# A two-stage graph network on one core: the two mean layers sum gathered rows inside the transposed tile, with weights in the one-hot matrix

## The chip, the core and the metric

The kernel runs on one NeuronCore of a Trainium2 chip. The metric is the device time of one execution, in microseconds (us), here the median of three runs. A core has five engines that run their own instruction streams and meet at semaphores: TensorE (PE in the profile; its weight loads are listed apart as PEld), VectorE (DVE), ScalarE (ACT), GpSimd (POOL) and SyncE (SP), which here only issues DMAs.

## What is computed

The input is a table `x` of 50,000 rows of 256 float32 numbers and 25,000 edges (`src`, `dst`). A first block (called A below) updates the rows with gated edge messages. Then two mean layers follow, B and C in the names of the program. Cut to what matters:

```python
def _gnn_layer(x, row, col, W, b, g, beta):
    agg = jax.ops.segment_sum(x[col], row, num_segments=n)
    deg = jax.ops.segment_sum(jnp.ones((row.shape[0],), x.dtype), row, num_segments=n)
    deg = jnp.maximum(deg, 1.0)[:, None]
    h = (x + agg / deg) @ W.T + b
    mu = jnp.mean(h, axis=-1, keepdims=True)
    var = jnp.mean(jnp.square(h - mu), axis=-1, keepdims=True)
    hn = (h - mu) * jax.lax.rsqrt(var + EPS) * g + beta
    return jax.nn.silu(hn)
...
h = jnp.maximum(_layernorm(x, axis=-1), 0.0)
x = x + gnn(h)          # layer B, then layer C, then the residual
```

## The kernel before

The rows are taken in 196 pairs of 128-row tiles (`K` = 196). Edges were sorted into slots earlier, one slot of 128 lanes for each tile: `row_of` holds, for each tile and lane, the table row to gather, and `lane_of` the lane of the tile to which that row is added. The mean is subtracted from the weights and biases beforehand, so a layer needs no mean of its own, only the sum of squares.

`mean_block` is one layer. Each engine runs its own loop over the pairs, six pairs to a turn (`run_steps`), with a fixed delay in pairs (the number in front of each function in the list) so that stages of different pairs overlap. Within one engine the order is fixed. For one pair k the stages are:

- SP (`load`, `store`, in C also `load_residual`): 256 KB of own rows into a ring of six buffers `hb`, the result out of another; in C also 256 KB of `xb`.
- POOL (`copy_rows`, `gather`): copies two columns of `row_of` (L1386), a small anchor multiply on `tick` (L80), then two indirect gathers (L1397), one for each tile, into a ring of six `nb`.
- DVE `one_hot` (L1499) makes for each tile a 128x128 matrix that is 1 where a lane belongs to a row.
- PE `aggregate`: `agg = hot^T nb` (L1418, 256 columns for each tile); in B two more products with a column of ones give the degree (L1416). DVE raises it to 1 and inverts it (L1507, L1512).
- DVE `mean` (L1523): `hm = agg * rdeg + hb`. PE `turn` (L1428): four transposes of `hm`. ACT `ht_out` (L1476): copies the transposed pair to SBUF.
- PE `layer`: for each tile the bias as a product with ones (L1439) and two products with the weights (L1441). DVE `by_gain` (L1533): `u = z * g`. ACT `square` (L1468): squares with a running sum.
- Every third pair ACT `root` (L1456) takes the square roots of the last six sums and DVE `invert` (L1542) their reciprocals. DVE `scale` (L1553), ACT `silu` (L1486), in C DVE `residual` (L1563), then the store.

A float32 product is two matmul rows in the trace. Block A (`gated_block`) already has, for its own rows, a form in which the transposed rows and the summed rows meet in one PSUM bank (L1064 transposes, L1066 products of 128 columns) and a bias that ACT writes into PSUM (L1170) ahead of products (L1098) that add to it.

Of the kernel before, what the change touches and what calls it, by code (L numbers as in the profile page):

```python
# [14 lines left out]
P = 128  # L15
D = 256
# [3 lines left out]
SC = 10  # L20
# [69 lines left out]
def program(nc, x, src, dst, attr, ew1, eb1, ew2, eb2, lew, leb, w1, b1, ln_g, ln_b, w2, b2,  # L90
# [23 lines left out]
    with whole:  # L114
        def keep(name, shape, dt):
# [7 lines left out]
        bias3 = {n: keep(n + "_3", [P, D], BF16) for n in ("b1", "bb0", "bb1")}  # L123
# [3 lines left out]
                for n in ("g0", "beta0", "g1", "beta1", "b2")}  # L127
        lane_of = {side: keep(f"lane_of_{side}", [P, NT], F32) for side in ("dst", "src")}
        row_of = {side: keep(f"row_of_{side}", [P, NT], I32) for side in ("dst", "src")}
        rdeg = keep("rdeg", [P, NT], F32)  # L130
# [19 lines left out]
        with edges:  # L150
            def ek(name, shape, dt):
# [22 lines left out]
        mean_block(nc, "B", N, PAIRS, TAIL, iota, ident, ones16, eps, w_sb["wt0"], bias3["bb0"],  # L174
                   wide["g0"], wide["beta0"], lane_of["src"], row_of["src"], rdeg, h2_rows, rows[0:MR + N, :], None, y_rows, banks)
        name_rows_of_y(nc, MR, N, row_of["src"])
        crowded_tiles(nc, "C", "src", EC, crowd, iota, lane_of, row_of, rows, N, banks)
        mean_block(nc, "C", N, PAIRS, TAIL, iota, ident, ones16, eps, w_sb["wt1"], bias3["bb1"],
                   wide["g1"], wide["beta1"], lane_of["src"], row_of["src"], rdeg, y_rows, rows, x1_rows, out, banks)


def load_and_prepare(nc, dims, e, iota, ident, ones16, eps, w_sb, bias3, lng_sb, lnb_sb, wide, slots, a):
# [3 lines left out]
    with own:  # L186
# [3 lines left out]
        def sem(name):  # L190
# [3 lines left out]
        names = ("b1", "bb0", "bb1")  # L194
# [31 lines left out]
                 for n, j in (("g0", 0), ("g0", 1), ("beta0", 0), ("g1", 0), ("g1", 1), ("beta1", 0),  # L226
                              ("b2", 0), ("b2", 1))]
# [4 lines left out]
        centred_biases = [(raw[n][:, :], n) for n in ("bb0", "bb1")]  # L232
# [1048 lines left out]
def mean_block(nc, name, N, K, TAIL, iota, ident, ones16, eps, w, bias, g_wide, b_wide, lane_of, row_of, rdeg,  # L1281
               own_rows, table, residual_rows, result, banks):
# [4 lines left out]
    U = 6  # L1287
    last_layer = residual_rows is not None
    own = Phase(nc)
    with own:  # L1290
# [8 lines left out]
        hb = ring("hb", 6, [P, 512])  # L1299
        nb = ring("nb", 6, [P, 2, D])  # L1300
        rows_now = ring("rows_now", 6, [P, 2], I32)
        hot = ring("hot", 2, [P, 2, P])
        hm = ring("hm", 2, [P, 512])
        ht = ring("ht", 2, [P, 2, 2, P])
        tick = sb("tick", [P, 2])
        squares = ring("squares", 2, [P, 512])

        ss = ring("ss", 2, [P, 6])
        sd = ring("sd", 2, [P, 6])
        rs = ring("rs", 2, [P, 6])  # L1310
        u = ring("u", 6, [P, 512])
        v = ring("v", 2, [P, 512])
        y = ring("y", 6, [P, 512])
        dg = ring("dg", 2, [P, 2])
        if last_layer:
            xb = ring("xb", 6, [P, 512])
            res = ring("res", 6, [P, 512])
        agg_ps, ht_ps, z_ps, deg_ps = banks[0:2], banks[2:4], banks[4:6], banks[6:8]

        h_in = [sem(f"h_in{m}") for m in range(6)]  # L1320
        nb_in = [sem(f"nb_in{m}") for m in range(6)]
        stored = [sem(f"stored{m}") for m in range(6)]
        cleared = sem("cleared")
        rows_copied = sem("rows_copied")
        hot_made = sem("hot_made")
        agg_done = sem("agg_done")
        deg_raised = sem("deg_raised")
        rdeg_ready = sem("rdeg_ready")
        hm_ready = sem("hm_ready")
        ht_done = sem("ht_done")  # L1330
        ht_ready = sem("ht_ready")
        z_done = sem("z_done")
        ss_set = sem("ss_set")
        ss_done = sem("ss_done")
        sd_done = sem("sd_done")
# [4 lines left out]
        if last_layer:  # L1340
            x_in = [sem(f"x_in{m}") for m in range(6)]
            res_ready = sem("res_ready")

        with nc.Block() as block:
            @block.sync
            def _(sp):
                def load(i, c):
                    k = U * i + c
                    wait(sp, hm_ready, k - 5)
                    full = not (isinstance(k, int) and k == K - 1)  # L1350
                    lanes = P if full else TAIL
                    sp.dma_start(hb[c % 6][0:lanes, :], pair_rows(own_rows, k) if full else last_rows(own_rows, k, lanes)).then_inc(h_in[c % 6], 16)

                def load_residual(i, c):
                    k = U * i + c
                    wait(sp, res_ready, k - 5)
                    full = not (isinstance(k, int) and k == K - 1)
                    lanes = P if full else TAIL
                    sp.dma_start(xb[c % 6][0:lanes, :],
                                 pair_rows(residual_rows, k) if full else last_rows(residual_rows, k, lanes)).then_inc(x_in[c % 6], 16)  # L1360

                def store(i, c):
                    k = U * i + c
                    full = not (isinstance(k, int) and k == K - 1)
                    lanes = P if full else TAIL
                    sp.wait_ge(res_ready if last_layer else y_ready, k + 1)
                    b = res if last_layer else y
                    sp.dma_start(pair_rows(result, k) if full else last_rows(result, k, lanes),
                                 b[c % 6][0:lanes, :]).then_inc(stored[c % 6], 16)

                if last_layer:
                    run_steps(sp, K, U, [(0, load), (9, load_residual), (15, store)])
                else:
                    run_steps(sp, K, U, [(0, load), (14, store)])
                for m in range(6):
                    sp.wait_ge(stored[m], 16 * ((K - m + 5) // 6))

            @block.gpsimd
            def _(pool):
                pool.memset(tick[:, :], 0.0).then_inc(cleared, 1)  # L1380
                pool.wait_ge(cleared, 1)

                def copy_rows(i, c):
                    k = U * i + c
                    wait(pool, nb_in[c % 6], 32 * (i + c // 6))
                    pool.tensor_copy(rows_now[c % 6][:, :], row_of[:, bass.ds(2 * k, 2)]).then_inc(rows_copied, 1)  # L1386

                def gather(i, c):
                    k = U * i + c
                    wait(pool, agg_done, k - 5)  # L1390
                    pool.wait_ge(rows_copied, k + 1)  # L1391
                    if isinstance(k, int) and k < 6:
                        pool.memset(nb[c][:, :, :], 0.0).then_inc(cleared, 1)
                        pool.wait_ge(cleared, k + 2)
                    anchor_on_pool(pool, tick)
                    for j in range(2):
                        pool.indirect_dma_start(  # L1397
                            out=nb[c % 6][:, j, :], out_offset=None, in_=table,
                            in_offset=bass.IndirectOffsetOnAxis(ap=rows_now[c % 6][:, j:j + 1], axis=0),
                            bounds_check=table.shape[0] - 1, oob_is_err=False).then_inc(nb_in[c % 6], 16)  # L1400

                run_steps(pool, K, U, [(0, copy_rows), (0, gather)])

            @block.tensor
            def _(pe):
                def aggregate(i, c):
                    k = U * i + c
                    pe.wait_ge(hot_made, k + 1)
                    pe.wait_ge(nb_in[c % 6], 32 * (i + c // 6 + 1))
                    wait(pe, hm_ready, k - 1)  # L1410
                    if not last_layer:
                        wait(pe, deg_raised, k - 1)

                        halves = hot[c % 2][:, :, :].bitcast(BF16).rearrange("p j (n w) -> p j n w", w=2)
                        for j in range(2):
                            pe.matmul(deg_ps[c % 2][:, 2 * j:2 * j + 1], halves[:, j, :, 1], ones16[:, 0:1], start=True, stop=True)  # L1416
                    for j in range(2):
                        last = pe.matmul(agg_ps[c % 2][:, j * D:(j + 1) * D], hot[c % 2][:, j, :], nb[c % 6][:, j, :],  # L1418
                                         start=True, stop=True)
                    last.then_inc(agg_done, 1)  # L1420

                def turn(i, c):
                    k = U * i + c
                    pe.wait_ge(hm_ready, k + 1)
                    wait(pe, ht_ready, k - 1)
                    for f in range(2):
                        for j in range(2):
                            last = pe.matmul(ht_ps[c % 2][:, (2 * f + j) * P:(2 * f + j + 1) * P],  # L1428
                                             hm[c % 2][:, j * D + f * P:j * D + (f + 1) * P], ident[:, :],
                                             is_transpose=True, start=True, stop=True)  # L1430
                    last.then_inc(ht_done, 1)

                def layer(i, c):
                    k = U * i + c
                    pe.wait_ge(ht_ready, k + 1)
                    wait(pe, ss_done, k - 1)
                    for j in range(2):
                        part = z_ps[c % 2][:, j * D:(j + 1) * D]
# [5 lines left out]
                run_steps(pe, K, U, [(1, aggregate), (3, turn), (5, layer)])  # L1444

            @block.scalar
            def _(act):
                def root(i, c):

                    k = U * i + c  # L1450
                    if c % 3 != 2 and not (isinstance(k, int) and k == K - 1):
                        return
                    group = (U // 3) * i + c // 3
                    wait(act, rs_done, group - 1)
                    act.wait_ge(ss_done, k + 1)
# [140 lines left out]
```

## Time and profile before

| what | value |
|---|---|
| median of 3 runs | 3287.86 us (3284.8 to 3288.72) |
| span of the profiled execution, first to last instruction | 3281.0 us |
| PE, DVE, ACT, POOL busy, share of the span | 88%, 79%, 73%, 69% |
| layer B, first to last instruction of its loop | about 1821 to 2523 us |
| layer C | about 2530 to 3281 us |

The span is what the trace accounts for; the profiled execution has no listed time beside it, and the 6.9 us up to the median are taken as what lies around the span. Busy shares are means over stages with different limits, so each stage is to be read by itself.

### The profile page before, as it was taken

The numbers are of one execution on the slowest core, as the hardware profiler recorded it, in microseconds if no ns is written. First come the engines' busy times: TensorE is split into PE (matmuls) and PEld (weight loads), VectorE is DVE, ScalarE is ACT, GpSimd is POOL, SyncE is SP. The second block draws the span as 40 slices with busy tenths as digits, with TensorE's granted clock in tenths as the row PEclk, the third lists the DMA queues.
The fourth block names the chain that finished last, engine by engine and source line by source line (L and its number), as shares of the span: only waits on it lengthen the run. The fifth ranks groups of instructions, "written<-read, shape, count | busy, mean of one in ns | idle before, by whom it ended". The sixth has DMA issues, their size and how long they took to land. (4 is left out here: it accounts for less than half of the span.)

```text
span 3281.0 us, 74224 instructions
## 1 busy us (share of the span) xinstructions
PE 2882.6 (88%) x15684; PEld 2288.5 (70%) x15684; DVE 2596.0 (79%) x9105; ACT 2379.8 (73%) x5401; POOL 2254.3 (69%) x3396
## 2 busy tenths in 40 slices
PE   3767666499999999999998699999996899999997
PEld 1333333288888888888887588888885777777775
DVE  4767777578888888888887488888886788889888
ACT  1434444378888888888888388888886677777777
POOL 4777777576666666666663577777774777777774
PEclk9777877699999999999999799999998999999999
DMA  3222222334444444454444366666664688888886
GB/s 89 78 84 95 92 90 90 111 118 159 158 159 162 160 158 158 158 163 160 157 157 137 117 191 193 192 192 191 192 191 134 207 251 250 250 249 255 252 247 203
DMA packets 315743, 545.49 MB, mean 166 GB/s; under 512 B 80575, under 2 KB 83560, under 8 KB 315523
## 3 DMA queue, kind: packets, MB, share of 16 engines
q1 hardware_dynamic: 233696, 438.90, 40.9%
q0 software_dynamic: 78400, 103.22, 11.7%
q10 hardware_dynamic: 3554, 2.45, 0.3%
q14 instruction: 73, 0.60, 0.1%
q8 instruction: 20, 0.33, 0.0%
HBM read 389.78 MB, written 231.70 MB: 189 GB/s over the span
## 5 line engine op out<-in xcount | busy, mean ns | idle before, releaser
L1397 POOL DMA_INDIRECT C_nb<-rows,C_rows_now x392 | 429.1, 1095 | 145.9 <-issue 138.6
L1037 POOL DMA_INDIRECT mb<-rows,rows_now x392 | 407.5, 1040 | 175.9 <-issue 175.0
L1397 POOL DMA_INDIRECT B_nb<-rows,B_rows_now x392 | 401.8, 1025 | 157.7 <-issue 157.4
L1441 PE MATMUL bank<-wt_sb,C_ht 128*128 128x256 f32 x1568 | 395.6, 382 | 0.0
L1078 PE MATMUL bank<-w_sb,ht 128*128 128x256 f32 x1568 | 394.6, 381 | 0.0
L1441 PE MATMUL bank<-wt_sb,B_ht 128*128 128x256 f32 x1568 | 392.8, 380 | 0.0
L1098 PE MATMUL bank<-w_sb,r 128*128 128x256 f32 x1568 | 371.1, 380 | 3.0 <-ACT r L1159 3.0
L1098 PEld LDWEIGHTS bank<-w_sb,r 128*128 128x128 f32 x1568 | 283.0, 190 | 33.9 <-ACT r L1159 3.5
L1441 PEld LDWEIGHTS bank<-wt_sb,C_ht 128*128 128x128 f32 x1568 | 269.3, 192 | 46.3 <-issue 0.6
L1078 PEld LDWEIGHTS bank<-w_sb,ht 128*128 128x128 f32 x1568 | 268.4, 191 | 45.9 <-issue 0.3
L1441 PEld LDWEIGHTS bank<-wt_sb,B_ht 128*128 128x128 f32 x1568 | 267.3, 190 | 45.5
L1418 PE MATMUL bank<-C_nb,C_hot 128*128 128x256 f32 x784 | 213.0, 395 | 80.9 <-DMA C_nb<-rows,C_rows_now 55.8
L1135 ACT ACTIVATE z<-bank,nm,rs 128x256 f32<-128x256 f32 x392 | 200.2, 561 | 106.7 <-DVE nm L1243 106.2
L1066 PE MATMUL bank<-hotA,mb 128*128 128x128 f32 x1568 | 272.7, 276 | 0.0
L1476 ACT ACTIVATE C_ht<-bank 128x512 f32<-128x512 f32 x196 | 117.1, 597 | 194.4 <-PE bank L1441 167.6
L516 POOL DMA_INDIRECT xg<-in_x_dram,row_now x196 | 203.7, 1039 | 73.8 <-issue 73.4
L1043 POOL DMA_INDIRECT slots_src<-entry_nowA,place_nowA x196 | 201.3, 1027 | 76.7 <-issue 58.1
L1066 PEld LDWEIGHTS bank<-hotA,mb 128*128 128x128 f32 x1568 | 238.1, 192 | 5.0
L498 POOL DMA_INDIRECT slots_dst<-entry_now_dst,place_now_dst x196 | 202.4, 1033 | 53.5 <-issue 53.2
L1418 PEld LDWEIGHTS bank<-C_nb,C_hot 128*128 128x128 f32 x784 | 139.8, 191 | 139.1 <-issue 109.1
L569 PE MATMUL bank<-hot_dst,rest 128*128 128x392 bf16 x196 | 83.9, 428 | 173.5 <-DVE picked_dst L650 173.5
L1476 ACT ACTIVATE B_ht<-bank 128x512 f32<-128x512 f32 x196 | 117.1, 598 | 161.0 <-PE bank L1441 115.3
(211 smaller groups left out, 8260.0 us busy)
## 6 DMA issues: line engine op xcount, KB each, us to landing
xb<-in_x_dram SPq DMA_DIRECT2D x195, 256.0 KB
x_rows<-x1b SPq DMA_DIRECT2D x195, 256.0 KB
rows<-h2b SPq DMA_DIRECT2D x195, 256.0 KB
B_hb<-rows SPq DMA_DIRECT2D x195, 256.0 KB
rows<-B_y SPq DMA_DIRECT2D x195, 256.0 KB
C_hb<-rows SPq DMA_DIRECT2D x195, 256.0 KB
C_xb<-x_rows SPq DMA_DIRECT2D x195, 256.0 KB, 3.6
out_dram<-C_res SPq DMA_DIRECT2D x195, 256.0 KB
```

Source lines behind the costliest of these rows:

```text
L498: pool.indirect_dma_start(out=slots, out_offset=bass.IndirectOffsetOnAxis(ap=place_now[c % 2][:, u:u + 1], axis=0), in_=entry_now[c % 2][: ...
L516: pool.indirect_dma_start(out=xg[c % 6][:, u, :], out_offset=None, in_=x, in_offset=bass.IndirectOffsetOnAxis(ap=row_now[c % 6][:, u:u + 1 ...
L1037: pool.indirect_dma_start(out=mb[c % 8][:, j, :], out_offset=None, in_=msg_rows, in_offset=bass.IndirectOffsetOnAxis(ap=rows_now[c % 8][:, ...
L1043: pool.indirect_dma_start(out=slots, out_offset=bass.IndirectOffsetOnAxis(ap=place_now[c % 4][:, 0:1], axis=0), in_=entry_now[c % 4][:, :] ...
L1066: last = pe.matmul(to, mb[c % 8][:, j, f * P:(f + 1) * P], hot[c % 2][:, j, :], start=False, stop=True)
L1078: last = pe.matmul(part, ht[c % 2][:, f, j, :], w_sb["w1"][:, f, :], start=False, stop=(f == 1))
L1098: last = pe.matmul(o_ps[c % 2][:, j * D:(j + 1) * D], r[c % 2][:, f, j, :], w_sb["w2"][:, f, :], start=False, stop=True, skip_group_check= ...
L1135: last = act.activation(to[:, j * D:(j + 1) * D], of[:, j * D:(j + 1) * D], func, bias=nm[s % 2][:, m:m + 1], scale=rs[s % 2][:, m:m + 1])
L1397: pool.indirect_dma_start(out=nb[c % 6][:, j, :], out_offset=None, in_=table, in_offset=bass.IndirectOffsetOnAxis(ap=rows_now[c % 6][:, j: ...
L1418: last = pe.matmul(agg_ps[c % 2][:, j * D:(j + 1) * D], hot[c % 2][:, j, :], nb[c % 6][:, j, :], start=True, stop=True)
L1441: last = pe.matmul(part, ht[c % 2][:, f, j, :], w[:, f, :], start=False, stop=(f == 1))
L1476: act.activation(ht[c % 2][:, :, :, :].rearrange("p f j n -> p (f j n)"), ht_ps[c % 2][:, :], ACT.Copy).then_inc(ht_ready, 1)
```

## The change

The mean layers are rewritten; A is untouched. What it does:

- **PE.** Own rows `hb` are transposed straight into PSUM (L1460 of the new kernel), and the gathered rows are added there by products of 128 columns whose moving operand is the one-hot matrix (L1462). The four transposes of `hm`, the aggregation of 256 columns, the two bias products and in B the two degree products are gone. The result banks `z_ps` and transposed banks `ht_ps` become rings of three.
- **DVE.** `mean` is gone; `one_hot` multiplies by 1/degree in the same instruction (`weight`). In B the degree comes from a new `degree`: the tile's lanes, broadcast to all partitions from a new DRAM table `lane_rows`, are compared with each lane and summed; every third pair `weigh` inverts six of them.
- **ACT.** `root` is gone; `put_bias` copies the bias, kept for all partitions (`bb0`, `bb1` in `wide`), into the PSUM bank that `layer` adds to. `square` scales by 0.0625, so that its sum is the mean square.
- **POOL.** No copy of rows and no anchor: the gathers take their offsets from `row_of` itself, in straight code without a loop. Every third pair POOL adds `EPS` to six mean squares and raises them to the power -0.5.
- **SP.** In B one more load for each pair, `load_lanes` (two table rows of 256 bytes, read for every partition).
- **New phase** `lanes_in_rows` ahead of B writes `lane_rows`: four transposes, copies, DMAs. The setup loads four more 128 KB tiles of bias and splits two biases less.
- **Delays.** `layer` follows the sum by one pair (two before), `by_gain` stands three steps behind `one_hot` (six before), `scale` seven (ten before).

On TensorE, in the middle of layer B, one pair before (hot, nb, hm, ht are the tiles named above, bb_3 the bias):

```order
L1416 MATMUL bank<-ones,B_hot 128x1 x2
L1418 MATMUL bank<-B_nb,B_hot 128x256 x2
L1428 MATMUL bank<-ident,B_hm 128x128 x4
L1439 MATMUL bank<-bb_3,ones 128x256
L1441 MATMUL bank<-wt_sb,B_ht 128x256 x2
```

and one pair after:

```order
L1460 MATMUL bank<-ident,B_hb 128x128
L1462 MATMUL bank<-B_hot,B_nb 128x128
L1460 MATMUL bank<-ident,B_hb 128x128
L1462 MATMUL bank<-B_hot,B_nb 128x128
L1460 MATMUL bank<-ident,B_hb 128x128
L1462 MATMUL bank<-B_hot,B_nb 128x128
L1460 MATMUL bank<-ident,B_hb 128x128
L1462 MATMUL bank<-B_hot,B_nb 128x128
L1472 MATMUL bank<-wt_sb,B_ht 128x256 x4
```

Before, the last two rows stand twice for a pair. After, sums and transposes alternate and the four products of the layer follow each other with nothing between.

On GpSimd, in the middle of layer C, one pair and the start of the next before:

```order
L1397 DMA C_nb2<-rows,C_rows_now2 128x256 x2
L1386 ISA
L1386 COPY C_rows_now3<-row_of_src 128x2
L87 REGISTER_ALU
L1391 REGISTER_ALU
L80 TENSOR_TENSOR C_tick<-C_tick 128x1
L1397 DMA C_nb3<-rows,C_rows_now3 128x256 x2
```

and three pairs after (var and rs are the mean squares and the powers, six at a time):

```order
L1445 TENSOR_SCALAR C_var1<-C_ss1 128x6
L1447 TENSOR_TENSOR C_rs1<-C_var1,C_power 128x6
L1436 DMA C_nb0<-rows,row_of_src 128x256 x2
L1436 DMA C_nb1<-rows,row_of_src 128x256 x2
L1436 DMA C_nb2<-rows,row_of_src 128x256 x2
L1445 TENSOR_SCALAR C_var0<-C_ss0 128x6
L1447 TENSOR_TENSOR C_rs0<-C_var0,C_power 128x6
```

The copy and the anchor of every pair are gone, and two new operations stand behind every sixth gather.

The core of the diff:

```diff
+                for k in range(K + AFTER):
+                    if k < K:
+                        wait(pool, ht_done, k - R + 1)
+                        for j in range(2):
+                            pool.indirect_dma_start(
+                                out=nb[k % R][:, j, :], out_offset=None, in_=table,
+                                in_offset=bass.IndirectOffsetOnAxis(ap=row_of[:, 2 * k + j:2 * k + j + 1], axis=0),
+                                bounds_check=table.shape[0] - 1, oob_is_err=False).then_inc(nb_in[k % R], 16)
+                    p = k - AFTER
+                    if p >= 0 and (p % 3 == 2 or p == K - 1):
+                        g = p // 3
+                        pool.wait_ge(ss_done, p + 1)
+                        wait(pool, v_ready, 3 * (g - 1))
+                        pool.tensor_scalar(var[g % 2][:, :], ss[g % 2][:, :], EPS, None, ALU.add).then_inc(var_done, 1)
+                        pool.wait_ge(var_done, g + 1)
+                        pool.tensor_tensor(rs[g % 2][:, :], var[g % 2][:, :], power[:, :], ALU.pow).then_inc(rs_done, 1)
...
+                            pe.matmul(to, hb[c % R][:, j * D + f * P:j * D + (f + 1) * P], ident[:, :],
+                                      is_transpose=True, start=True, stop=False)
+                            last = pe.matmul(to, nb[c % R][:, j, f * P:(f + 1) * P], hot[c % 2][:, j, :],
+                                             start=False, stop=True)
...
-                        pe.matmul(part, ones16[:, :], bias[:, :], start=True, stop=False)
                         for f in range(2):
-                            last = pe.matmul(part, ht[c % 2][:, f, j, :], w[:, f, :], start=False, stop=(f == 1))
+                            last = pe.matmul(z_ps[c % 3][:, j * D:(j + 1) * D], ht[c % 2][:, f, j, :], w[:, f, :],
+                                             start=False, stop=True, skip_group_check=True)
...
+                def put_bias(i, c):
+                    k = U * i + c
+                    wait(act, ss_done, k - 2)
+                    act.activation(z_ps[c % 3][:, :], bias_wide[:, :], ACT.Copy).then_inc(biased, 1)
...
+                def load_lanes(i, c):
+                    k = U * i + c
+                    wait(sp, deg_done, k - R + 3)
+                    sp.dma_start(lanes[c % R][:, :],
+                                 lane_rows[bass.ds(2 * k, 2), :].rearrange("a b -> (a b)").partition_broadcast(P)).then_inc(lanes_in[c % R], 16)
...
+                        last = dve.tensor_scalar(same[2 * (c % 2) + j][:, :], lanes[c % R][:, j * P:(j + 1) * P],
+                                                 lane_of[:, bass.ds(2 * k + j, 1)], 0.0, ALU.is_equal, ALU.add,
+                                                 accum_out=deg[c // 3 % 2][:, m:m + 1])
...
+                        last = dve.tensor_scalar(hot[c % 2][:, j, :], iota[:, 0:P], lane_of[:, bass.ds(2 * k + j, 1)],
+                                                 weight[:, bass.ds(2 * k + j, 1)], ALU.is_equal, ALU.mult)
...
+                run_steps(act, K, U, [(1, ht_out), (0, put_bias), (7, silu), (2, square)])
...
+                if last_layer:
+                    run_steps(dve, K, U, [(3, by_gain), (9, residual), (7, scale), (0, one_hot)])
+                else:
+                    run_steps(dve, K, U, [(7, by_gain), (11, scale), (0, degree), (1, weigh), (4, one_hot)])
```

## Rows read from the trace of the kernel before

**Rows 1.** Stretches inside B and C, gathers alone: count, clock, DMA share, GB/s.

```profile
1900.00:2400.00 500.00, 298.76 (x292) 1.00 0.63 192
2650.00:3150.00 500.00, 297.89 (x273) 1.00 0.81 251
```

**Rows 2.** Groups on GpSimd from 2600 to 3200 us, in C, costliest first.

```profile
L1397 POOL DMA_INDIRECT C_nb<-rows,C_rows_now x328 | 359.6, 1096 | 121.8 <-issue 115.8 <-PE bank L1418 2.2
...
L80 POOL TENSOR_TENSOR C_tick<-C_tick 128x1 f32<-128x1 f32 x163 | 51.7, 317 | 14.0
```

**Rows 3.** GpSimd in order of time, one pair of B: start, length, idle before.

```profile
2102.27 1.05 POOL L1397 DMA_INDIRECT B_nb<-rows,B_rows_now  x1 [0.52 <-issue]
2103.62 1.00 POOL L1397 DMA_INDIRECT B_nb<-rows,B_rows_now  x1 [0.30 <-issue]
2104.61 0.23 POOL L1386 COPY B_rows_now<-row_of_src 128x2 int32 x1
2104.93 0.19 POOL L80 TENSOR_TENSOR B_tick<-B_tick 128x1 f32<-128x1 f32 x1
2105.64 1.05 POOL L1397 DMA_INDIRECT B_nb<-rows,B_rows_now  x1 [0.52 <-issue]
```

**Rows 4.** TensorE in order of time, one pair of B.

```profile
2101.45 0.19 PE L1416 MATMUL bank<-ones,B_hot 128*128 128x1 bf16 x2
...
2102.45 0.60 PE L1428 MATMUL bank<-ident,B_hm 128*128 128x128 f32 x4
2102.88 0.27 PE L1439 MATMUL bank<-bb,ones 128*128 128x256 bf16 x1
...
2104.83 0.19 PE L1416 MATMUL bank<-ones,B_hot 128*128 128x1 bf16 x2
```

**Rows 5.** TensorE's waits in C, from 2580 to 3240 us.

```profile
PE bank L1418 <- DMA C_nb<-rows,C_rows_now: 26.8, 42, 2.2
```

**Rows 6.** TensorE in order of time in block A.

```profile
1002.87 0.27 PE L1064 MATMUL bank<-ident,h 128*128 128x128 f32 x1
...
1004.20 1.89 PE L1098 MATMUL bank<-w_sb,r 128*128 128x256 f32 x8
1005.93 0.60 PE L1087 MATMUL bank<-ident,z 128*128 128x128 f32 x4
```

**Rows 7.** GpSimd in the edge stage, a gather right behind gathers.

```profile
309.29 1.00 POOL L516 DMA_INDIRECT xg<-in_x_dram,row_now  x1 [0.30 <-issue]
```

**Rows 8.** All engines in B: PE, PEld, DVE, ACT, POOL busy; then groups on ScalarE.

```profile
1900.00:2400.00 500.00, 496.16 (x2928) 414.22 (x2927) 431.92 (x1365) 412.49 (x1024) 370.44 (x585) 1.00 0.63 192
L1486 ACT ACT_TABLE_LOAD x132 | 169.4, 1283 | 2.5 <-DVE C_v L1553 0.2
L1170 ACT ACTIVATE bank<-b_wide 128x512 f32<-128x512 f32 x196 | 115.6, 590 | 0.0
```

**Rows 9.** VectorE in order of time, one pair of C.

```profile
2854.37 0.87 DVE L1553 SCALAR_TENSOR_TENSOR C_v<-C_u,C_rs,beta_wide 128x256 f32<-128x256 f32 x2
2855.38 0.69 DVE L1533 TENSOR_TENSOR C_u<-bank,g_wide 128x512 f32<-128x512 f32 x1
2855.99 0.68 DVE L1563 TENSOR_TENSOR C_res<-C_y,C_xb 128x512 f32<-128x512 f32 x1
2856.59 0.47 DVE L1499 TENSOR_SCALAR C_hot<-iota,lane_of_src 128x128 f32<-128x128 f32 x2
```

**Rows 10.** All engines in a stretch of 5 us of C; the last two are DMA share, GB/s.

```profile
2585.00:2590.00 5.00, 4.70 (x28) 3.81 (x26) 5.00 (x14) 3.58 (x8) 4.12 (x5) 1.00 0.93 301
```

**Rows 11.** DMA issues: KB each, us from issue to landing.

```profile
C_xb<-x_rows SPq DMA_DIRECT2D x195, 256.0 KB, 3.6
```

**Rows 12.** Sums of C on TensorE: ns of one, first and last start.

```profile
L1418 PE MATMUL bank<-C_nb,C_hot x784: 379/379/767, 2538.3 to 3251.6; 128*128 128x256 f32 x196
```

**Rows 13.** Bias loads of the setup; GpSimd's first instruction of C.

```profile
19.51 0.98 ACTq L268 DMA_DIRECT2D b_wide<-in_L_gnn_b_dram  x2
2529.61 0.10 POOL L1380 MEMSET C_tick<- 128x2 f32 x1 [1.98 <-POOLq L74]
```

More of the change, by code:

```diff
@@ L1334, in mean_block @@
         ss_done = sem("ss_done")
-        sd_done = sem("sd_done")
+        var_done = sem("var_done")
         rs_done = sem("rs_done")
@@ L1340, in mean_block, with ends_group @@
         if last_layer:
-            x_in = [sem(f"x_in{m}") for m in range(6)]
+            x_in = [sem(f"x_in{m}") for m in range(R)]
             res_ready = sem("res_ready")
+        else:
+            lanes_in = [sem(f"lanes_in{m}") for m in range(R)]
+            deg_done = sem("deg_done")
+            weighed = sem("weighed")
+        def ends_group(k, c):
+            return c % 3 == 2 or (isinstance(k, int) and k == K - 1)
         with nc.Block() as block:
@@ L1371, in _ @@
                 if last_layer:
-                    run_steps(sp, K, U, [(0, load), (9, load_residual), (15, store)])
+                    run_steps(sp, K, U, [(0, load), (8, load_residual), (15, store)])
                 else:
-                    run_steps(sp, K, U, [(0, load), (14, store)])
-                for m in range(6):
-                    sp.wait_ge(stored[m], 16 * ((K - m + 5) // 6))
+                    run_steps(sp, K, U, [(0, load_lanes), (0, load), (14, store)])
+                for m in range(R):
+                    sp.wait_ge(stored[m], 16 * ((K - m + R - 1) // R))
@@ L1378, in _ @@
             @block.gpsimd
             def _(pool):
[L1380 to L1400, printed above, removed]
@@ L1402, in _ @@
-                run_steps(pool, K, U, [(0, copy_rows), (0, gather)])
+                pool.memset(power[:, :], -0.5).then_inc(cleared, 1)
+                for m in range(R):
+                    pool.memset(nb[m][:, :, :], 0.0).then_inc(cleared, 1)
+                pool.wait_ge(cleared, R + 1)
+                for k in range(K + AFTER):
[14 more added lines that the diff above has]
+                        pool.tensor_tensor(rs[g % 2][:, :], var[g % 2][:, :], power[:, :], ALU.pow).then_inc(rs_done, 1)
@@ L1404, in _, with turn_and_sum @@
             @block.tensor
             def _(pe):
-                def aggregate(i, c):
+                def turn_and_sum(i, c):
                     k = U * i + c
                     pe.wait_ge(hot_made, k + 1)
[L1409 to L1420, printed above, removed]
@@ new lines, in degree @@
+                def degree(i, c):
+                    k = U * i + c
+                    dve.wait_ge(lanes_in[c % R], 16 * (i + c // R + 1))
+                    dve.wait_ge(deg_done, k + 1)
+                    if c % 3 == 0:
+                        wait(dve, weighed, (U // 3) * i + c // 3 - 1)
+                    for j in range(2):
+                        m = 2 * (c % 3) + j
+                        last = dve.tensor_scalar(same[2 * (c % 2) + j][:, :], lanes[c % R][:, j * P:(j + 1) * P],
+                                                 lane_of[:, bass.ds(2 * k + j, 1)], 0.0, ALU.is_equal, ALU.add,
+                                                 accum_out=deg[c // 3 % 2][:, m:m + 1])
+                    last.then_inc(deg_done, 1)
@@ L1495, in one_hot, with weigh @@
+                def weigh(i, c):
+                    k = U * i + c
+                    if not ends_group(k, c):
+                        return
+                    dve.wait_ge(deg_done, k + 3)
+                    n = 2 * (c % 3) + 2
+                    dve.reciprocal(weight[:, bass.ds(2 * (k - c % 3), n)], deg[c // 3 % 2][:, 0:n]).then_inc(weighed, 1)
                 def one_hot(i, c):
                     k = U * i + c
-                    wait(dve, agg_done, k - 1)
-                    for j in range(2):
-                        last = dve.tensor_scalar(hot[c % 2][:, j, :], iota[:, 0:P], lane_of[:, bass.ds(2 * k + j, 1)], None,
-                                                 ALU.is_equal)
@@ L1528, in by_gain @@
+                    last.then_inc(hot_made, 1)
                 def by_gain(i, c):
```

211 lines of the change are left out of this document (104 added, 107 removed).

## Prediction

> **What bounds the kernel now.** The change touches layers B and C and a little setup, so I read those stages by themselves, first by stretches of 500 us. A pair has two gathers, so 292 gathers in B are 146 pairs, 500 / 146 = 3.42 us for a pair; 273 in C are 136.5, 3.66 us [rows 1]. TensorE's clock is 1.00, its upper level (2.4 GHz), in both, so no step is slow for its clock.
>
> Next, who sets these two paces. In order of time TensorE in B starts one pair's degree at 2101.45 and the next one's at 2104.83: 3.38 us, of which the sums with the degree take 1.00, the transposes 0.43, bias and weights 1.95 [rows 4]. It is busy 496 of 500 us there [rows 8]. So B runs at TensorE's pace, plus 0.04. GpSimd stands right beside it: from one pair's first gather to the next it takes 2105.64 - 2102.27 = 3.37 us, with no wait for another engine in it: 1.05 and 1.00 for the gathers, 0.30 between them, copy 0.23, anchor 0.19, the gaps around these, 0.52 ahead of the next gather [rows 3].
>
> In C the degree's 0.05 is gone, TensorE needs 3.33 and takes 3.66; it waits for gathers [rows 5]. GpSimd's groups tell why: in 600 us its gathers are busy 359.6 and the idle time in front of them, put down to issue and hardly to anything else, is 121.8; with the anchor's 51.7 + 14.0 and the copies the 600 us are full [rows 2]. Its operations are longer here than in B (gather 1.096 on average, anchor 0.317 against 0.19). So C is paced by GpSimd, and B by both.
>
> **The change, part by part**, for a pair in steady state.
>
> *TensorE.* The new sum and the new layer exist in A: from the first transpose at 1002.87 to the first second-layer product at 1004.20 four transposes and four sums take 1.33; the eight rows of a layer without bias take 1005.93 - 1004.20 = 1.73 [rows 6]. Sum 3.06 us, against 3.38 and 3.33.
>
> *GpSimd.* Copy and anchor go. A gather behind a gather starts 0.30 after it [rows 7], with the same 0.30 in B [rows 3]. Three pairs in B: 6 x 1.025 + 5 x 0.30 = 7.65. Then the sum with EPS, taken as a copy (0.23), a gap of 0.09 as between copy and anchor, the power, and the next gather, which in B starts 0.71 after the anchor does however short that is [rows 3]. No row shows a power. From below it costs an anchor's 0.19, from above the longest thing that GpSimd does here, a gather's 1.05. Up to about 0.55 the 0.71 hides it; I take 0.6, nearer the anchor, since it is the same kind of instruction on six columns instead of one. Three pairs: 7.65 + 0.23 + 0.09 + 0.75 = 8.72, 2.91 for a pair; 3.06 at 1.05. In C, with 1.096 for a gather and 0.32 for the first small operation: 6.58 + 1.50 + 0.32 + 0.09 + 0.75 = 9.24, 3.08 for a pair; 3.23 at the upper bound. So GpSimd stays beside TensorE, no longer ahead of it.
>
> *ScalarE.* In B it is busy 412.5 of 500 us [rows 8], 2.82 for a pair. Two table loads of 1.283 in three pairs go (0.86), and the root's share (0.1); the bias comes, 0.59 [rows 8]: 2.45. It stays below TensorE, so these savings buy nothing by themselves.
>
> *VectorE.* The mean goes (0.9); the steps left in C are 0.61 by start to start for the gain, 0.60 residual, 0.87 scale, 0.47 one-hot: 2.55 [rows 9]. This is also a loop: TensorE's sum of pair k+3 needs a one-hot that stands behind the gain of pair k, which needs pair k's layer. TensorE has 1.33 + 1.73 = 3.06 of other work in between, so it is covered with 0.5 to spare. In B the degree takes the residual's place: two comparisons of 128 columns, between the one-hot's 0.47 (the same size) and the scaling's 0.87, so 2.4 to 2.8 in all, with some 0.1 for the waits. Covered, narrowly; past 3.06 each 0.1 us costs 20 us.
>
> *SP.* B's new load is issued behind an own-rows load and a store. From the sum of pair k-7, which frees both, to the sum of pair k-4, which stands behind pair k's degree on VectorE, there are 3 x 3.06 - 1.33 = 7.85 us. It needs three issues of about 0.5 each (two on ScalarE's queue take 0.98 [rows 13]), the landing (3.6 for a load four times as large [rows 11]), and 1.3 on VectorE: 6.4. Hidden; late if it lands after more than 5.
>
> *DMA.* B moves far less than C. C moves 251 GB/s x 3.66 us = 919 KB for a pair at a share of 0.81 [rows 1]. In a full stretch 301 GB/s go with 0.93 [rows 10], so at a share of 1.0 about 324: 2.84 us for a pair. At 3.06 the share would be 0.93.
>
> The Trainium skill ("DMA: Bandwidth & Descriptors", Specifications) gives about 358 GB/s as the limit of HBM for a core; by that an estimate for C's transfers is 2.57 us, they would have half a microsecond to spare, rival 3 below would fall away, and with C at 3.10 the sum would be 3106. No stretch of this trace moves as much, the row is measured under this very load, and the sum and the chances go by the row.
>
> So B goes to 3.06, plus the 0.04 that it has above TensorE's work now: **3.10**. In C three resources stand at 3.06, 3.08 and 2.84; I add 0.12 to the highest, under half of the 0.29 that C now stands above GpSimd's 3.37, for transfers that run into each other: **3.20**.
>
> *Ends.* From its last sum at 3251.6 [rows 12] C takes 29 us to the end of the span. The new order goes through it with fewer steps of delay: sum 1.33, copy 0.6, layer 1.73, gain 0.69, squares 0.85, power about 1.1, scale, silu and residual 2.2, store about 3, some 12, with queueing 17. I take 12 off for each layer. Against that, five more clearings of `nb` ahead of the first gather, about 3 for each layer (bounds 0 and 4); the new phase, 2.0 of boundary [rows 13] and about 4 for transposes, copies and a landing as above; four more loads of 0.49 in the setup [rows 13] with their transfer, less what VectorE saves, about 3 (bounds 0 and 6).
>
> **Sum**, against the span of 3281.0: B 196 x (3.42 - 3.10) = 63; C 196 x (3.66 - 3.20) = 90; ends 24 - 6; new phase -6; setup -3. Together 162, a span of 3119. The median is 6.9 above the profiled span; I leave that as it is: **3126 us**.
>
> **Rivals.**
> 1. *The power is dear, and slows the kernel.* It stands in one place, between every sixth gather and the next, and GpSimd is the pacing engine now. With p us for it, three pairs take 8.12 + p in B and 8.64 + p in C (beyond the 1.05), so the two paces add up to (16.76 + 2p) / 3. They add up to 7.08 before; with 9 us of the other terms the change breaks even at p = 2.3, and every further us costs 131: at p = 4, about 3508 us. For it: nothing in the trace says what a power costs, and the upper bound is only another kind of instruction. Against: only six columns. 0.12.
> 2. *The power, or longer gathers, cost GpSimd somewhat more* (p from 1.05 to 2.3): at 1.6, paces of 3.24 and 3.41: 196 x (7.08 - 6.65) + 9 = 93, 3195 us. 0.14.
> 3. *C runs into the DMA.* For it: 0.93 of share with 3.06. Against: rings of six pairs smooth it. At 3.45 in C: 3126 + 49 = 3175 us. 0.11.
> 4. *B's lane load is late.* If it lands after 6 us, B goes round in (1.33 + 1.6 + 6 + 1.35) / 3 = 3.43, and has no gain: 3126 + 65 = 3191 us. 0.05.
> 5. *All this cancels to within 0.2%*: 0.02.
>
> **How the numbers follow.** My forecast has 0.56, with a range of its own from 3090 (both layers at 3.06: 35 less) to 3165 (3.15 and 3.35). About 0.2% is what a measurement of this kernel can tell from no change. Cases 2 to 4 are faster too: faster 0.86, same 0.02, slower 0.12. From 3088 to 3240 the range holds the forecast and cases 2 to 4, and leaves out case 1 and a bit below.
>
> **What would show it.** Gathers of C by start: 196 pairs at 3.2, B at 3.1; six gathers 1.3 to 1.4 apart, then two small operations. TensorE's sum and layer at 1.33 and 1.73, its idle time small and released by gathers in C if at all. Wrong: a power row longer than 1.05; VectorE's degree released by the load of lanes; TensorE waiting for one-hots; a clock below 1.00 in C.

## Result and profile after

The changed kernel takes 3215.03 us (median of 4 runs, 3213.69 to 3218.62), the kernel before 3288.29 in the same comparison: a ratio of 0.9781, 95% interval 0.9767 to 0.9794. It is faster by 73 us; 162 were forecast for a time of 3126. The profiled execution took 3215.76 us, its span is 3214.1. In every run that lists both, the time is 1.6 to 2.0 us more than the span. So of the 6.9 us that were taken for what lies around the span before, only about 1.7 are that: by this estimate the execution profiled before took some 3283 us, 5 less than the median. By spans the change is therefore 67 us, by medians 73.

By stage, from the first gather of B to the first of C, and from there to the end of the span: B 672.0 us instead of 708.6, C 713.0 instead of 749.5; what lies ahead of B grew by 6.2 (first gather of B at 1829.05 instead of 1822.86). So each layer gave 37 us. The forecast's terms make 72 for B, 102 for C and 12 lost ahead of B, where the clearings of C's `nb` count to B's stretch and those of B's to what lies ahead.

The steady stretch of B with all engines, columns as in [rows 8]:

```profile
1900.00:2400.00 500.00, 476.33 (x3025) 417.71 (x3024) 391.79 (x1409) 363.31 (x1061) 407.62 (x403) 1.00 0.75 218
```

The gathers alone, as in [rows 1] (B, C, and C in the stretch that the experiments below use):

```profile
1900.00:2400.00 500.00, 323.85 (x301) 1.00 0.75 218
2650.00:3150.00 500.00, 319.77 (x279) 1.00 0.81 257
2600.00:3050.00 450.00, 287.97 (x252) 1.00 0.80 256
```

301 gathers are 150.5 pairs, 3.32 us for a pair in B (3.42 before, 3.10 forecast); 279 are 3.58 in C (3.66 before, 3.20 forecast). TensorE is now idle 24 us of B's 500.

GpSimd in order of time, one group of three pairs of B, which answers to [rows 3]:

```profile
2099.73 0.28 POOL L1445 TENSOR_SCALAR B_var<-B_ss 128x6 f32<-128x6 f32 x1
2100.09 1.36 POOL L1447 TENSOR_TENSOR B_rs<-B_var,B_power 128x6 f32<-128x6 f32 x1
2101.64 1.37 POOL L1436 DMA_INDIRECT B_nb<-rows,row_of_src  x1 [0.19 <-PE bank L1462]
2103.32 1.00 POOL L1436 DMA_INDIRECT B_nb<-rows,row_of_src  x1 [0.30 <-issue]
2104.62 1.26 POOL L1436 DMA_INDIRECT B_nb<-rows,row_of_src  x1 [0.30 <-issue]
...
2108.80 0.99 POOL L1436 DMA_INDIRECT B_nb<-rows,row_of_src  x1 [0.30 <-issue]
2109.82 0.28 POOL L1445 TENSOR_SCALAR B_var<-B_ss 128x6 f32<-128x6 f32 x1
```

The order is the one forecast: six gathers, two small operations. But the group takes 2109.82 - 2099.73 = 10.09 us, 3.36 for a pair, with no wait longer than 0.31 in it. The power takes 1.36, more than the upper bound (1.05). And the gather behind it starts 0.19 after the power's end and then takes 1.37: 1.56 from the small operation's end to the gather's end, as behind the anchor before (0.52 and 1.05 in [rows 3]). The prediction had 0.15 and an ordinary 1.025 there. The 0.71 that was to hide a short operation hides nothing of one this long.

The groups on GpSimd in C (2600 to 3050 us) answer to [rows 2]:

```profile
L1436 POOL DMA_INDIRECT C_nb<-rows,row_of_src x252 | 288.9, 1147 | 72.3 <-issue 72.3
L1447 POOL TENSOR_TENSOR C_rs<-C_var,C_power 128x6 f32<-128x6 f32 x42 | 73.3, 1744 | 3.5
L1445 POOL TENSOR_SCALAR C_var<-C_ss 128x6 f32<-128x6 f32 x42 | 11.8, 280 | 1.2
```

288.9 + 72.3 + 73.3 + 3.5 + 11.8 + 1.2 = 451: the 450 us are full, and GpSimd waits for no other engine. The power is 1.74 on average here. How that reaches TensorE is in C's list of waits (2580 to 3080 us):

```profile
POOL C_nb L1436 <- issue: 80.4, 280, 0.4
...
DVE C_v L1576 <- POOL C_rs L1447: 58.3, 46, 1.6
PE bank L1460 <- DVE C_hot L1558: 57.7, 46, 1.6
```

TensorE waited for gathers before [rows 5]; now it doesn't. VectorE's scaling waits for the power, once in each group; the one-hot stands behind the scaling in VectorE's order; TensorE's sum waits for the one-hot, as often and as long. The prediction's loop through VectorE didn't have this path.

TensorE's own terms came out as forecast (answering to [rows 4] and [rows 6]): in B the sum starts at 2100.08, the layer at 2101.41 (1.33), and the layer of the next pair takes from 2105.06 to 2106.79 (1.73).

```profile
2100.08 0.27 PE L1460 MATMUL bank<-ident,B_hb 128*128 128x128 f32 x1
...
2101.41 1.89 PE L1472 MATMUL bank<-wt_sb,B_ht 128*128 128x256 f32 x8
2103.68 0.33 PE L1460 MATMUL bank<-ident,B_hb 128*128 128x128 f32 x1 [0.38 <-DVE B_hot L1558]
...
2105.06 1.89 PE L1472 MATMUL bank<-wt_sb,B_ht 128*128 128x256 f32 x8
2106.79 0.27 PE L1460 MATMUL bank<-ident,B_hb 128*128 128x128 f32 x1
```

### The profile page after: what moved, and what is told of

It reads as the page before. It is cut to its first block and busy times, and to the rows that moved or that the text cites. A ratio compares the mean times of both kernels' runs of the same rounds, so it can differ in the third digit from the quotient of the medians.

```text
span 3214.1 us, 72496 instructions
## 1 busy us (share of the span) xinstructions
PE 2790.6 (87%) x16086; PEld 2284.0 (71%) x16086; DVE 2395.2 (75%) x8645; ACT 2220.9 (69%) x5399; POOL 2308.0 (72%) x2874
## 5 line engine op out<-in xcount | busy, mean ns | idle before, releaser
L1436 POOL DMA_INDIRECT C_nb<-rows,row_of_src x392 | 445.0, 1135 | 113.2 <-issue 112.1
L1436 POOL DMA_INDIRECT B_nb<-rows,row_of_src x392 | 419.6, 1070 | 113.7 <-issue 107.7
L1472 PE MATMUL bank<-wt_sb,C_ht 128*128 128x256 f32 x1568 | 370.8, 380 | 0.0
L1460 PE MATMUL bank<-ident,C_hb 128*128 128x128 f32 x784 | 218.9, 279 | 82.0 <-DVE C_hot L1558 75.6
L1462 PE MATMUL bank<-B_hot,B_nb 128*128 128x128 f32 x1568 | 272.8, 276 | 0.0
L1462 PE MATMUL bank<-C_hot,C_nb 128*128 128x128 f32 x1568 | 272.6, 276 | 0.0
L1494 ACT ACTIVATE bank<-bb_wide 128x512 f32<-128x512 f32 x392 | 237.6, 606 | 34.6 <-PE bank L1478 34.6
L1504 ACT ACTIVATE B_squares<-bank 128x256 f32<-128x256 f32 x392 | 146.5, 379 | 165.3 <-DVE B_u L1566 165.3
L1460 PE MATMUL bank<-ident,B_hb 128*128 128x128 f32 x784 | 218.7, 279 | 37.1 <-DVE B_hot L1558 35.7
L1462 PEld LDWEIGHTS bank<-C_hot,C_nb 128*128 128x128 f32 x1568 | 242.5, 195 | 7.1
```

Of the source, the lines that this page charges most:

```text
L1436: pool.indirect_dma_start(out=nb[k % R][:, j, :], out_offset=None, in_=table, in_offset=bass.IndirectOffsetOnAxis(ap=row_of[:, 2 * k + j:2 ...
L1460: pe.matmul(to, hb[c % R][:, j * D + f * P:j * D + (f + 1) * P], ident[:, :], is_transpose=True, start=True, stop=False)
L1462: last = pe.matmul(to, nb[c % R][:, j, f * P:(f + 1) * P], hot[c % 2][:, j, :], start=False, stop=True)
L1472: last = pe.matmul(z_ps[c % 3][:, j * D:(j + 1) * D], ht[c % 2][:, f, j, :], w[:, f, :], start=False, stop=True, skip_group_check=True)
L1494: act.activation(z_ps[c % 3][:, :], bias_wide[:, :], ACT.Copy).then_inc(biased, 1)
```

## Experiments

Theory: the power's duration on GpSimd, which paces both layers, ate the missing gain. Rivals: the stop in the row of gathers as such, C's transfers, or some other part of the change. Paces below are gathers counted from 1900 to 2400 us (B) and from 2600 to 3050 (C); by that measure the changed kernel has 3.32 and 3.57, the kernel before 3.42 and 3.66.

**A multiplication in the power's place.**

```diff
-pool.tensor_tensor(rs[g % 2][:, :], var[g % 2][:, :], power[:, :], ALU.pow).then_inc(rs_done, 1)
+pool.tensor_tensor(rs[g % 2][:, :], var[g % 2][:, :], power[:, :], ALU.mult).then_inc(rs_done, 1)
```

> The changed kernel with GpSimd's power replaced by a multiplication of the same two tiles, in the same place with the same waits; it leaves out the power, so the rows aren't normalised. Price theory: the power's duration is what holds GpSimd's groups of three pairs at 10.09 us in B and about 10.6 in C. With 0.25 us instead of 1.36 and 1.78 they take 8.98 and 9.07, 2.99 and 3.02 for a pair, less than TensorE's 3.06; so both layers go to 3.10 to 3.15 for a pair from 3.285 and 3.527, and the time to 3105 to 3126 us. Rival, place: it is the stop behind every sixth gather that costs (the wait for the squares, and the 1.57 us from an operation's end to the end of the gather behind it), whatever the operation: 3190 us or more. Rival, transfers: B gains its 0.15 to 0.18, but C is held by its DMA at 3.4: about 3155 to 3160 us, and gathers in C wait for nothing.

3109.97 us, ratio 0.9458 (0.944 to 0.9476); 318 and 286 gathers, 3.14 and 3.15 for a pair. All engines in C:

```profile
2600.00:3050.00 450.00, 446.61 (x2856) 396.33 (x2855) 375.94 (x858) 338.39 (x1001) 353.74 (x380) 1.00 0.89 291
```

The groups on GpSimd in the same stretch:

```profile
L1436 POOL DMA_INDIRECT C_nb<-rows,row_of_src x286 | 323.4, 1131 | 91.2 <-issue 91.2
L1447 POOL TENSOR_TENSOR C_rs<-C_var,C_power 128x6 f32<-128x6 f32 x47 | 17.6, 374 | 3.9
```

The same stops and waits with a short operation: 105 us less, TensorE busy 447 of 450 us. The price of the power was the cause; neither the stop nor C's transfers (0.89 of share, 291 GB/s) held the kernel. The rest of the forecast nearly stands: with a cheap operation the time is 3110, forecast 3126, and the pairs take 3.14 and 3.15, forecast 3.10 and 3.20.

Two groups of C in this run, each from the multiplication to the gather behind it:

```profile
2618.51 0.20 POOL L1447 TENSOR_TENSOR C_rs<-C_var,C_power 128x6 f32<-128x6 f32 x1
2619.23 1.34 POOL L1436 DMA_INDIRECT C_nb<-rows,row_of_src  x1 [0.52 <-issue]
...
2628.27 0.56 POOL L1447 TENSOR_TENSOR C_rs<-C_var,C_power 128x6 f32<-128x6 f32 x1
2628.99 1.33 POOL L1436 DMA_INDIRECT C_nb<-rows,row_of_src  x1 [0.16 <-issue]
```

The gather starts 0.72 after the start of either one, so up to about 0.56 the 0.71 does hide a short operation, as the prediction read it.

**Two powers.**

```diff
+pool.tensor_tensor(spare[:, :], var[g % 2][:, :], power[:, :], ALU.pow)
 pool.tensor_tensor(rs[g % 2][:, :], var[g % 2][:, :], power[:, :], ALU.pow).then_inc(rs_done, 1)
```

> The changed kernel with a second power of the same size ahead of the first in each group, its result unused. Price theory: GpSimd's groups get longer by a power each, 1.36 us in B and 1.78 in C, with small gaps 0.45 to 0.5 and 0.6 to 0.65 for a pair; over 196 pairs each 205 to 225 us: 3420 to 3440 us. Rival, another pace: if GpSimd isn't what sets the pace of the changed kernel (VectorE's queue or the transfers do), part of it is hidden: under 3330 us.

3362.96 us, ratio 1.0237 (1.022 to 1.0254): 148 more than the changed kernel, less than expected, and more than the rival allows. The groups of C say why:

```profile
L1448 POOL TENSOR_TENSOR C_spare<-C_var,C_power 128x6 f32<-128x6 f32 x38 | 59.6, 1570 | 3.2
L1449 POOL TENSOR_TENSOR C_rs<-C_var,C_power 128x6 f32<-128x6 f32 x38 | 50.7, 1335 | 0.0
```

A power right behind a power takes 1.31 in B and 1.34 in C. B's pace rose to 3.70, by 0.38 (1.31 / 3 = 0.44). C's rose to 3.86, by 0.29: together the two take 2.91, 1.16 more than the one of 1.74, and the gathers are a little shorter (1.110 for 1.147). So C's 1.74 holds some 0.4 that isn't the power's own. GpSimd is full here too: the groups of C, with the gathers (258.7 + 66.4) and the sums (12.1 + 1.1), add up to 452 for the 450 us.

**Other widths.**

```diff
-rs = ring("rs", 2, [P, 6])
+rs = ring("rs", 2, [P, 12])
...
+if last_layer:
     pool.tensor_tensor(rs[g % 2][:, :], var[g % 2][:, :], power[:, :], ALU.pow).then_inc(rs_done, 1)
+else:
+    pool.tensor_tensor(rs[g % 2][:, 1:6], var[g % 2][:, 1:6], power[:, 1:6], ALU.mult)
+    pool.tensor_tensor(rs[g % 2][:, 0:1], var[g % 2][:, 0:1], power[:, 0:1], ALU.pow).then_inc(rs_done, 1)
```

> The changed kernel with other widths of the power: in B one column of the six, the other five by a multiplication ahead of it (it leaves out five of six roots there), in C twelve columns of which six are unused. What is measured is the power's row at 1 and 12 columns beside 1.36 (B) and 1.78 (C) at 6, and the layers' paces. Price by column: about 0.23 and 0.30 us a column, so B's power falls to 0.3 and B to 3.10 for a pair (with the multiplication's 0.3 still hidden), C's rises to 3.5 and C to 4.1: B 36 us less, C 115 more, about 3295 us. Fixed price: the rows stay at 1.4 and 1.8; B pays the multiplication, 0.1 for a pair, and C nothing: about 3235 us.

3229.82 us, ratio 0.9826 (0.981 to 0.9842). The time is near the one for a fixed price, the rows are not: B gained (3.16) and C lost (3.78). In the groups on GpSimd:

```profile
L1453 POOL TENSOR_TENSOR B_rs<-B_var,B_power 128x1 f32<-128x1 f32 x53 | 32.8, 618 | 0.0
...
L1450 POOL TENSOR_TENSOR C_rs<-C_var,C_power 128x12 f32<-128x12 f32 x40 | 100.7, 2517 | 3.3
```

C's groups fill the 450 us again (the power's 104.0, gathers 332.7 and the sums 13.2, with their idle time), so GpSimd is the pace. TensorE's clock was 0.95 there on average, and 0.95 in C with two powers: mostly 1.00, its upper level of 2.4 GHz, with short falls to 0.50, its lower one of 1.2 GHz (here from 2630 to 2632 us, after TensorE had been busy 1.87 of 4 us). The power takes 0.62 on average for one column, 1.36 for six (B), 2.52 for twelve (C). Some of these are held up by VectorE (see the last section); rows that are not:

```profile
2252.32 0.57 POOL L1453 TENSOR_TENSOR B_rs<-B_var,B_power 128x1 f32<-128x1 f32 x1
...
2512.53 2.31 POOL L1450 TENSOR_TENSOR C_rs<-C_var,C_power 128x12 f32<-128x12 f32 x1
```

From 0.57, 1.36 and 2.31 it is 0.16 a column on top of about 0.4. Neither theory had both parts. Power for more pairs at once saves GpSimd only the 0.4 and the lead-in.

**The root back on ScalarE.** The root is ScalarE's and its reciprocal VectorE's, as in the kernel before; the sums, the bias on ScalarE and the straight gathers stay.

```diff
-pool.tensor_scalar(var[g % 2][:, :], ss[g % 2][:, :], EPS, None, ALU.add).then_inc(var_done, 1)
-pool.tensor_tensor(rs[g % 2][:, :], var[g % 2][:, :], power[:, :], ALU.pow).then_inc(rs_done, 1)
+act.activation(var[c // 3 % 2][:, :], ss[c // 3 % 2][:, :], ACT.Sqrt, bias=eps[:, 0:1]).then_inc(var_done, 1)
+dve.reciprocal(rs[c // 3 % 2][:, :], var[c // 3 % 2][:, :]).then_inc(rs_done, 1)
```

> The changed kernel with one part undone: the root is ScalarE's again and the reciprocal VectorE's, as in the kernel before, and GpSimd only gathers. GpSimd then takes 6 x (1.02 + 0.30) = 7.9 us for three pairs, 2.64 for a pair. Theory: the pace goes over to ScalarE with its 2.45 for a pair, two table loads of 1.28 in three pairs (0.86) and the root: 3.4 in both layers, so B loses 0.12 a pair and C gains 0.12: 3205 to 3230 us. Rival: the table loads lie in ScalarE's idle time, TensorE sets the pace with 3.06 to 3.15, and the time is 3105 to 3130 us, so that GpSimd's power was the wrong part of the change.

3157.83 us, ratio 0.9608 (0.9592 to 0.9624): 57 less than the changed kernel, between theory and rival.

```profile
2600.00:3050.00 450.00, 444.72 (x2767) 385.43 (x2766) 368.22 (x877) 447.30 (x1109) 286.40 (x278) 1.00 0.87 282
```

ScalarE (fourth) is busy 447 of 450. TensorE shows 445, but its work for a pair is 3.06 us, and from 2580 to 3080 us ScalarE waits for no other engine. So ScalarE is the pace, as the theory said; but 278 gathers make 3.24 for a pair and not 3.4, which leaves 3.24 - 0.95 = 2.29 for its other steps where the prediction had 2.45. Keeping the table loads costs less than GpSimd's power.

**The straight gathers alone**, in the kernel before.

```diff
-pool.tensor_copy(rows_now[c % 6][:, :], row_of[:, bass.ds(2 * k, 2)]).then_inc(rows_copied, 1)
-anchor_on_pool(pool, tick)
-    in_offset=bass.IndirectOffsetOnAxis(ap=rows_now[c % 6][:, j:j + 1], axis=0),
+    in_offset=bass.IndirectOffsetOnAxis(ap=row_of[:, 2 * k + j:2 * k + j + 1], axis=0),
```

> The kernel before with one part of the change alone: its gathers unrolled and straight from the index tile, without the copy and the anchor; degree by matmul, bias by matmul and root on ScalarE as before. GpSimd's pair is then 1.02 to 1.10 twice and two gaps of 0.30, 2.64 to 2.8 us. Theory: B is at TensorE's own 3.38 already and stays at 3.38 to 3.42; C falls from 3.66 to TensorE's 3.33 or ScalarE's 3.4, so 3.35 to 3.45: 45 to 60 us less, about 3235 us. Rival: C was held by transfers or by ScalarE's table loads, and not by the copy and the anchor: 3270 us or more.

3199.31 us, ratio 0.9713 (0.9697 to 0.9729). This part alone gives more than the whole change. B goes to 3.38 as expected (296 gathers, TensorE busy 500 of 500), C to 3.24, 0.1 further than expected (278 gathers):

```profile
2600.00:3050.00 450.00, 450.00 (x2494) 385.83 (x2493) 447.08 (x1154) 383.20 (x973) 309.33 (x278) 1.00 0.89 283
```

TensorE and VectorE are both full there. From the ratios, step by step and in this order: straight gathers 0.0287 or 94 us, the new sums and the bias 0.0105 or 35 us more (root still on ScalarE), and the root's move to GpSimd gives back 0.0173 or 57: 72 in all.

**The root on ScalarE, once for six pairs.** As two runs above, with twelve columns and twelve tiles of `u`.

```diff
+def ends_six(k, c):
+    return c % 6 == 5 or (isinstance(k, int) and k == K - 1)
...
-u = ring("u", 6, [P, 512])
+u = ring("u", 12, [P, 512])
...
-run_steps(act, K, U, [(1, ht_out), (0, put_bias), (7, silu), (3, root), (2, square)])
+run_steps(act, K, U, [(1, ht_out), (0, put_bias), (10, silu), (3, root), (2, square)])
```

> The changed kernel with the root on ScalarE once for six pairs (twelve columns) and the reciprocal on VectorE, so with half the table loads of the run in which ScalarE had it once for three; twelve tiles for u instead of six, scaling, silu, residual and stores three steps later. There ScalarE was full at 3.18 for a pair, of which 0.95 were table loads and root. With 0.48 it comes to 2.7. Theory: TensorE's 3.06 is then the pace, 3.10 to 3.13 in both layers as with the multiplication; three steps more at each layer's end cost about 10 us a layer; and the kernel computes the whole reference: 3105 to 3130 us, 85 to 110 less than the changed kernel. Rival: the pair of table loads, 2.9 us with the root, holds up the row of copies behind it however seldom it comes, and a longer wait for six pairs' squares stops VectorE: 3150 us or more.

3132.95 us, ratio 0.9515 (0.9499 to 0.953): 82 to 88 us less than the changed kernel (by medians and by ratios), 3 more than the range expected, and the shortest time but for the run that leaves the power out. Windows of B and C:

```profile
1900.00:2400.00 500.00, 487.86 (x3115) 430.06 (x3113) 408.58 (x1477) 438.44 (x1169) 312.05 (x312) 1.00 0.78 225
2600.00:3050.00 450.00, 447.87 (x2865) 396.44 (x2864) 378.96 (x884) 400.94 (x1078) 291.80 (x287) 1.00 0.89 292
```

C is at TensorE's pace (448 of 450 us, 3.14 for a pair). B stays at 3.21; from 1930 to 2380 us TensorE waits 28.2 us for one-hots there and VectorE 14.0 for the loads of lanes:

```profile
PEld bank L1455 <- DVE B_hot L1562: 19.3, 37, 1.4
...
DVE B_same L1543 <- DMA B_lanes<-lane_rows: 14.0, 24, 1.2
PE bank L1455 <- DVE B_hot L1562: 8.9, 16, 1.1
```

**C's residual add moved** behind the one-hot.

```diff
-run_steps(dve, K, U, [(3, by_gain), (9, residual), (7, scale), (0, one_hot)])
+run_steps(dve, K, U, [(3, by_gain), (7, scale), (0, one_hot), (9, residual)])
```

> The changed kernel with one step moved: in C VectorE's residual add stands behind the scaling and the one-hot instead of ahead of them; B is as it was. Theory: C's power takes 1.71 instead of 1.36 because VectorE's residual add, which reads and writes SBUF alone, runs beside it in 61 of 66 groups; the same add made the multiplication 0.56 instead of 0.20. With the add elsewhere the power's row in C is 1.36, C loses 0.1 to 0.15 for a pair and the time 20 to 30 us: about 3188 us. Rival: the 0.35 us has another cause (C's transfers, for example), the row stays at 1.7 and the time at 3210 us or more. A one-hot ahead of the residual add can also come 0.7 us earlier for TensorE; since GpSimd has no free time in C, that alone gives nothing.

3197.49 us, ratio 0.9715 (0.9699 to 0.9731): 17 to 22 less than the changed kernel. B is unchanged, C goes from 3.57 to 3.44.

```profile
L1436 POOL DMA_INDIRECT C_nb<-rows,row_of_src x262 | 300.5, 1147 | 75.7 <-issue 75.7
L1447 POOL TENSOR_TENSOR C_rs<-C_var,C_power 128x6 f32<-128x6 f32 x43 | 58.5, 1361 | 3.6
```

The power is back at 1.36, as in B: VectorE, which waits for it, runs nothing beside it in 61 of 66 groups. So the 0.38 between 1.74 and 1.36 came from VectorE's add. The gathers stayed at 1.147, so their share of C's excess isn't explained by the power's neighbour.

## Why the prediction was wrong

- **The failed step: GpSimd's power at 0.6 us.** "From below it costs an anchor's 0.19, from above the longest thing that GpSimd does here, a gather's 1.05": it took 1.36 in B and 1.74 in C. Neither row bounded it: a bound from above by another kind of instruction is none. The anchor was the wrong neighbour too: a power of one column already takes 0.57 against its 0.19, and the price grows with the columns (1.36 at 6, 2.31 at 12).
- **The gather behind the power was taken too short.** "Up to about 0.55 the 0.71 hides it" holds (0.20 and 0.56 in the multiplication run). But for a longer power the sum has the gather start 0.15 behind it and take 1.025; it starts 0.19 behind and takes 1.37. With the measured powers in the rivals' formula the two paces add up to (16.76 + 1.36 + 1.74) / 3 = 6.62; measured are 3.32 + 3.58 = 6.90, forecast were 6.30. So by that formula the power's price makes 0.32 of the miss, and 0.28 is left. In B's group above this part is in the gathers: the six take 6.62 us there (1.37, 1.26 and four near 1.00) instead of 6 x 1.025 = 6.15; in C one takes 1.147 instead of 1.096. Why the others are longer isn't shown.
- **What happened is rival 2** ("the power, or longer gathers, cost GpSimd somewhat more"), with its 3195 us against 3215. It had 0.14, too little for a price without a row, on the engine that paced C and stood beside TensorE in B. Three signs of being wrong that the prediction named came: a power row longer than 1.05, TensorE waiting for one-hots, and, for 7 us of 450 in B, VectorE's degree released by the load of lanes.
- **Right, as the multiplication shows:** TensorE's 1.33 and 1.73, a clock of 1.00, VectorE's loop through the gain covered, C's transfers (rival 3) and B's lane load (rival 4) not the limit. The Trainium skill's limit of 358 GB/s ("DMA: Bandwidth & Descriptors", Specifications) let rival 3 fall away, and here the runs agree: C moves 291 to 292 GB/s with TensorE full. That is below the 324 by the prediction's row too, so they don't tell the two limits apart.
- **Ends:** ahead of B 12 forecast (setup 3, new phase 6, clearings 3), 6.2 measured. GpSimd's work just ahead of the new phase begins at 1818.98, before at 1818.94, so the setup cost nothing on balance; the new phase cost 3.9 and the clearings 2.2. The two layers gave 37 each; the steady paces account for 196 x 0.10 = 20 and 196 x 0.08 = 16 of it, and the remaining 17 and 21 stand beside 9 and 12 for the ends. The 6.9 for what lies around the span is 1.7 in the changed kernel.
- **A reading:** "TensorE needs 3.33" in C was too high. With the straight gathers alone it goes at 3.24. The sum didn't use it.
- **ScalarE** "savings buy nothing by themselves" hid the choice that mattered: after the change ScalarE is idle for 137 of B's 500 us, and GpSimd, which took over its root, has no free time in C.

## What to carry to other kernels

Before work moves to an engine that already paces a loop, ask for a row of that very operation on that engine; if there is none, the upper bound is open, and the chance of a dear operation has to be large. A saving on an engine with slack isn't a reason to load one without it: here half as many table loads on ScalarE beat none at all by 82 us. And when a change has several parts, time the cheapest one alone, since straight gathers gave more than the whole.

## What the runs showed of the hardware

GpSimd's operations are held up by some of VectorE's. Of 66 powers in C of the changed kernel 62 had the residual add as their longest neighbour on VectorE, and took 1.73 on average; of 66 in B 58 had the gain's multiplication, which reads PSUM, and took 1.36 (both counted by overlap in the trace). In the multiplication run it was 0.56 beside the residual add and 0.20 beside the gain.

What counts is which of the two runs first. Two groups of C in the changed kernel:

```profile
2854.01 0.68 DVE L1586 TENSOR_TENSOR C_res<-C_y,C_xb 128x512 f32<-128x512 f32 x1
2854.13 1.78 POOL L1447 TENSOR_TENSOR C_rs<-C_var,C_power 128x6 f32<-128x6 f32 x1
...
3202.17 1.35 POOL L1447 TENSOR_TENSOR C_rs<-C_var,C_power 128x6 f32<-128x6 f32 x1
3202.50 0.68 DVE L1586 TENSOR_TENSOR C_res<-C_y,C_xb 128x512 f32<-128x512 f32 x1
```

In 58 of the 62 the add had begun 0.1 to 0.2 us before the power, which then took 1.72 to 1.79. In the other four it began 0.3 us or more after the power's start; the power took 1.35 to 1.42 and the add its usual 0.68 to 0.69. With two powers the add began some 0.4 us into the second one in 22 groups, and 21 of these powers took 1.31, as those with nothing beside them. The one-hot holds a power up less: one of a single column took 0.67 at the median where the one-hot had begun some 0.1 us before (26 groups), instead of 0.57.

The scaling holds GpSimd up too; this is at the end of C in the changed kernel:

```profile
3201.11 0.87 DVE L1576 SCALAR_TENSOR_TENSOR C_v<-C_u,C_rs,beta_wide 128x256 f32<-128x256 f32 x2
...
3201.55 0.53 POOL L1445 TENSOR_SCALAR C_var<-C_ss 128x6 f32<-128x6 f32 x1 [7.74 <-ACT C_squares L1504]
```

The small addition takes 0.53 instead of 0.28. The Trainium skill says so ("GPSIMD Engine Reference", Specifications): GpSimd's interfaces to SBUF are shared with VectorE, and an instruction of VectorE with two inputs in SBUF contends. The trace agrees for the residual add and the scaling, whose inputs are both in SBUF; moving the add (the last run) took the power's 0.38 away.

Behind a small operation on GpSimd the next gather starts 0.71 to 0.72 us after that operation's start when it is short (the anchor before at 0.19, the multiplication at 0.20 and 0.56), and some 0.19 after its end when it is longer (powers of 0.57 to 2.7). This gather is longer than most: 1.37 at the median behind a power of six columns, 1.14 behind one of one column, 1.10 in B and 1.34 in C behind the multiplication, 1.05 behind the anchor before. Most gathers behind a gather take 1.00, with 0.30 ahead of them.
